# Two-layer attention and expert block on one core: the band mask of layer 0 moves from TensorE to VectorE and GpSimd

**Profile.** One profiled execution on the slowest core, in us unless ns is written; L12 is line 12 of the kernel. 1 busy time (PEld: TensorE's weight loads), 2 busy tenths in 40 slices (PEclk: granted clock), 3 DMA queues, 4 the chain that ended last, 5 costly groups with the idle time before them and its releaser, 6 DMA issues.

```text
span 742.8 us, 11535 instructions
## 1 busy us (share of the span) xinstructions
PE 599.8 (81%) x4183; PEld 306.1 (41%) x4183; DVE 436.3 (59%) x907; ACT 346.2 (47%) x757; POOL 111.9 (15%) x64
## 2 busy tenths in 40 slices
PE   0266698999999999476566988998989988889884
PEld 0144375565656556244222332333333333545442
DVE  4746553353535343334378877888887978675322
ACT  1132143333433333263130467776777766656761
POOL 3704700000000000721010000202020203030302
PEclk9957578999999999787555999999999999999997
DMA  8878433404040400108923202020202010000000
GB/s 259 288 145 220 123 56 53 65 14 69 13 69 17 61 14 11 48 14 196 306 85 105 38 5 43 2 46 1 47 0 48 0 40 8 13 7 12 16 7 15
DMA packets 64790, 47.97 MB, mean 65 GB/s; under 512 B 5787, under 2 KB 60699, under 8 KB 64609
## 3 DMA queue, kind: packets, MB, share of 16 engines
q1 hardware_dynamic: 63711, 45.13, 25.7%
q0 software_dynamic: 1024, 2.10, 1.0%
HBM read 28.86 MB, written 18.36 MB: 64 GB/s over the span
## 4 chain that ended last, share of the span: by engine, by line
PE 55%; DVE 19%; issue 9%; DMA 6%; ACT 5%; SPq 4%; another core or an unknown queue 2%; POOL 1%; POOLq 1%; ACTq 0%; DVEq 0%
PE PS L1379 10%; DVE mbuf L895 8%; PE PS L1415 7%; PE PS L1315 4%; PE PS L1430 3%; PE PS L1353 3%; PE PS L1342 3%; SPq L627 3%; PE PS L1304 3%; PE PS L1461 2%; PE PS L1345 2%; PE PS L1307 2%; ACT PT L1138 2%; PE PS L1453 2%; DVE xn_tok L806 2%
## 5 line engine op out<-in xcount | busy, mean ns | idle before, releaser
L895 DVE TENSOR_REDUCE mbuf<-PS 128x2 f32<-128x512 f32 (+1 forms) x384 | 222.3, 620 | 86.0 <-PE PS L1315 63.6
L1138 ACT ACTIVATE PT<-PS 128x512 f32<-128x512 f32 (+1 forms) x384 | 189.2, 544 | 93.2 <-PE PS L1345 44.8
L1379 PE MATMUL PS<-PT,V 128*32 128x160 f32 (+1 forms) x1024 | 92.1, 478 | 0.7 <-ACT PT L1138 0.7
L733 POOL TENSOR_TENSOR ms<-ms,halfneg 128x32 f32<-128x32 f32 x8 | 44.5, 5568 | 305.0 <-DVE ms L972 305.0
L1147 ACT COPY OT<-PS 128x256 f32<-128x256 f32 (+1 forms) x64 | 30.7, 479 | 85.8 <-PE PS L1379 78.4
L922 DVE SCALAR_TENSOR_TENSOR regB<-regB,PS 128x512 f32<-128x512 f32 x23 | 15.8, 688 | 82.1 <-PE PS L1416 82.1
L1304 PE MATMUL PS<-cb 128*128 128x320 bf16 x128 | 41.3, 331 | 15.2 <-issue 6.0
L1415 PE MATMUL PS<-regA,regB 128*128 x92 | 53.0, 658 | 0.5 <-issue 0.4
L1315 PE MATMUL PS<-xn_tok,xnT 50*128 50x256 bf16 x192 | 30.2, 312 | 22.0 <-DVE mbuf L895 18.8
L1389 PE MATMUL PS<-cf,OT 128*128 128x128 f32 x192 | 33.9, 286 | 16.5 <-ACT attn_tok L1163 7.6
L728 POOL DMA_INDIRECT regB<-Ys,posi x16 | 15.4, 960 | 208.1 <-DMA Ys<-regB 203.8
(11 more groups left out here) (180 smaller groups left out, 927.2 us busy)
## 6 DMA issues: line engine op xcount, KB each, us to landing
regA<-in_w SPq DMA_DIRECT2D x4, 1024.0 KB, 9.8
Q<-parts SPq DMA_DIRECT2D x8, 384.0 KB
K<-attn_tok SPq DMA_DIRECT2D x8, 384.0 KB
Qst<-Q SPq DMA_DIRECT2D x6, 384.0 KB
Kst<-K SPq DMA_DIRECT2D x6, 384.0 KB
regA<-in_w SPq DMA_DIRECT2D x4, 512.0 KB, 9.5
Q<-parts SPq DMA_DIRECT2D x8, 256.0 KB
K<-attn_tok SPq DMA_DIRECT2D x8, 256.0 KB
```

Of the source, the lines that this page charges most:

```text
L895: e.tensor_reduce(dst, bankA[s][:, 0:2 * w].rearrange("p (q n) -> p q n", q=2), AX.X, ALU.max).then_inc(out["A"], 1)
L1138: e.activation(pt[:, w * s:w * (s + 1)], bankB[s][:, 0:w], ACT.Exp).then_inc(out["B"], 1)
L1379: op = e.matmul(to, V[:, TPB * b + k, VW * h:VW * h + 32], rhs, start=k == 0, stop=k == 1, skip_group_check=True)
```

**Starting point.**

| | us |
|---|---|
| median of three runs (lowest, highest) | 743.39 (740.52, 743.52) |
| profiled execution, its span | 744.65, 742.8 |

**Reference program.**

```python
# layer 0: q, k, v from xn; head dimension 8, WINDOW = 32
scores = where(abs(key - query) <= 32, q @ k.T / sqrt(8), -inf)
attn = softmax(scores) @ v
x = x + attn + experts0(xn)          # top-1 of 8 experts, gated hidden layer
# layer 1: 32 half heads of dimension 4, no mask
w = softmax(q @ k.T / sqrt(4))
attn = (w[first half] - lam * w[second half]) @ v   # then a norm per head, and @ Wo
x = x + attn + experts1(xn1)         # top-2 of 8 experts, capacity 64
```

**Modification.**

- The mask matmuls of layer 0 go. In `first`, DVE adds the mask to the scores and takes the maximum in one instruction for each query tile, 160 columns, twice for each head. In `second` nothing is masked before the exponential; GpSimd afterwards writes zeros outside the band into PT with two affine selects for each unit (2 x 2 x 127 columns each, the second waiting on the first), and `values` waits for them.
- Heads of layer 0 lie in two row tiles from rows 0 and 64, half heads of layer 1 in four from rows 0, 32, 64 and 96; so stacks are loaded by twice the number of DMAs, onto twice the partitions and with half the columns.
- Each layer has three pairs of stacks of its own (layer 1's second and third over xn_tok and xnT). They are filled with -1 in Kst alone, four of them by DVE at the start, in place of the fills by GpSimd; the zeros in DRAM (Zd) and their loads into layer 1's Qst go. LEAD of layer 1 goes from 22 to 23 units.

```diff
-SCORE_ROWS = (66, 50)
+PARTS = (2, 4)
+ROWS = (TERMS * HD0, TERMS * HD1)
+MINUS_ONES = float(np.array([0xBF80BF80], np.uint32).view(np.float32)[0])
...
-LEAD = tuple(u + n for u, n in zip(UNITS, (4, 6)))
+LEAD = tuple(u + n for u, n in zip(UNITS, (4, 7)))
...
-def constants_masks():
+def band():
     p = np.arange(P)[:, None]
     c = np.arange(NX)[None, :]
-    mask = [np.where(np.abs(c - p) <= WINDOW, 0.0, -BIG), np.where(np.abs(c - WINDOW - p) <= WINDOW, 0.0, -BIG)]
-    parts = [np.eye(P), (p < np.arange(P)[None, :]), np.ones((P, P))] + mask
+    return [np.where(np.abs(c - p) <= WINDOW, 0.0, -BIG), np.where(np.abs(c - WINDOW - p) <= WINDOW, 0.0, -BIG)]
+
+
+def constants_bf16():
+    p = np.arange(P)[:, None]
+    parts = [np.eye(P), (p < np.arange(P)[None, :]), np.ones((P, P))]
...
-        say("fill_stacks")
...
-                    ("fill_stacks",) if (loaded + 2 * L) % 3 < 2 else ("refill",)) in said and (
-                    L == 0 or ("second", 0, UNITS[0] * (6 + loaded) - 1) in said) and (
+                    L == 0 or loaded == 0 or ("refill",) in said) and (
...
-        Qst = [sb(f"Qst{i}", [P, H, SEQ], BF16)[:, :, :] for i in range(2)]
-        Kst = [sb(f"Kst{i}", [P, H, SEQ], BF16)[:, :, :] for i in range(2)]
-        Qst.append(xnT[:, :].bitcast(BF16).rearrange("p (h n) -> p h n", h=H))
-        Kst.append(xn_tok[:, :, :].bitcast(BF16).rearrange("p t c -> p (t c)").rearrange("p (h n) -> p h n", h=H))
+
+        HB = H // 2
+        Qst = [[sb(f"Qst{i}", [P, HB, SEQ], BF16)[:, :, :] for i in range(3)], [sb("Qst3", [P, HB, SEQ], BF16)[:, :, :]]]
+        Kst = [[sb(f"Kst{i}", [P, HB, SEQ], BF16)[:, :, :] for i in range(3)], [sb("Kst3", [P, HB, SEQ], BF16)[:, :, :]]]
+        over_q = xnT[:, :].bitcast(BF16).rearrange("p (i h n) -> p i h n", i=2, h=HB)
+        over_k = xn_tok[:, :, :].bitcast(BF16).rearrange("p t c -> p (t c)").rearrange("p (i h n) -> p i h n", i=2, h=HB)
+        Qst[1] += [over_q[:, i, :, :] for i in range(2)]
+        Kst[1] += [over_k[:, i, :, :] for i in range(2)]
...
+                i, rows, pitch = b % 3, ROWS[L], P // PARTS[L]
                 e.wait_ge(terms[0], 48 * (4 * L + b // 2 + 1))
                 e.wait_ge(terms[1], 48 * (4 * L + b // 2 + 1))
-                e.wait_ge(stacks_set, 4 if i < 2 else 6)
-                at_ = attention_slots.index((L, b)) - 3
-                if at_ >= 0:
-                    before_L, before_b = attention_slots[at_]
-                    e.wait_ge(full["B"], 2 * use["B", ("second", before_L, UNITS[before_L] * (before_b + 1) - 1)] + 2)
-                for src, dst in ((Q6[L], Qst[i]), (K6[L], Kst[i])):
-                    for r in range(HALVES[L]):
-                        v = src[b // 2, :, :, b % 2, :].rearrange("t (d r h) n -> (t d) r h n", r=HALVES[L], h=H)[:, r, :, :]
-                        e.dma_start(dst[64 * r:64 * r + rows, :, :], v).then_inc(ld_stack[i], 16)
-                if L == 1 and b < 3:
-                    e.dma_start(Qst[i][rows:kA, :, :], Zd.rearrange("a b -> (a b)")[0:empty * H * SEQ].rearrange(
-                        "(r h n) -> r h n", r=empty, h=H)).then_inc(ld_stack[i], 16)
+                if L == 0 or i == 0:
+                    e.wait_ge(minus_set, 1)
+                else:
+                    e.wait_ge(refilled, 1)
+                if b >= 3:
+                    e.wait_ge(full["B"], 2 * use["B", ("second", L, UNITS[L] * (b - 2) - 1)] + 2)
+                for src, dst in ((Q6[L], Qst[L][i]), (K6[L], Kst[L][i])):
+                    for r in range(PARTS[L]):
+                        v = src[b // 2, :, :, b % 2, :].rearrange("t (d r h) n -> (t d) r h n", r=PARTS[L], h=HB)[:, r, :, :]
+                        e.dma_start(dst[pitch * r:pitch * r + rows, :, :], v).then_inc(ld_stack[L][i], 16)
...
-                Q = Qst[(b + 2 * L) % 3]
-                for r in range(HALVES[L]):
-                    e.dma_start(Q[64 * r + kA:64 * r + kA + 2, :, :], Mx[L][b, :, H * r:H * (r + 1), :]).then_inc(
-                        ld_max[i], 16)
+                for r in range(PARTS[L]):
+                    at_ = pitch * r + ROWS[L]
+                    e.dma_start(Qst[L][b % 3][at_:at_ + 2, :, :], Mx[L][b, :, HB * r:HB * (r + 1), :]).then_inc(ld_max[i], 16)
...
-            def fill_stacks():
-                for i in range(2):
-                    e.memset(Qst[i], 0.0).then_inc(stacks_set, 1)
-                    e.memset(Kst[i], -1.0).then_inc(stacks_set, 1)
...
-                e.memset(Qst[2], 0.0).then_inc(stacks_set, 1)
-                e.memset(Kst[2], -1.0).then_inc(stacks_set, 1)
+                e.memset(xn_tok[:, :, :], MINUS_ONES).then_inc(refilled, 1)
+
+            def second(L, n):
+                if L:
+                    return
+                me = "second", L, n
+                v = PT[pt_of[me] % N_PT][:, 0:4 * NX].rearrange("p (s k n) -> p s k n", s=2, k=2)
+                above, below = v[:, :, :, WINDOW + 1:], v[:, :, :, 0:P - 1]
+                e.wait_ge(out["B"], 2 * use["B", me] + 2)
+                e.affine_select(below, below, [[0, 2], [-WINDOW, 2], [1, P - 1]], ALU.is_ge, 0.0, base=WINDOW,
+                                channel_multiplier=-1).then_inc(below_cut, 1)
+                e.wait_ge(below_cut, n + 1)
+                e.affine_select(above, above, [[0, 2], [WINDOW, 2], [-1, P - 1]], ALU.is_ge, 0.0, base=-1,
+                                channel_multiplier=1).then_inc(cut, 1)
...
+            for k in Kst[0] + Kst[1][0:1]:
+                op = e.memset(k.bitcast(F32).rearrange("p h n -> p (h n)"), MINUS_ONES)
+            op.then_inc(minus_set, 1)
...
-                    dst = mbuf[i][:, :, (HEADS_A_UNIT[L] * u + s, H * s + u)[L]]
                     e.wait_ge(full["A"], 2 * use["A", ("first", L, n)] + s + 1)
-                    e.tensor_reduce(dst, bankA[s][:, 0:2 * w].rearrange("p (q n) -> p q n", q=2), AX.X, ALU.max).then_inc(
-                        out["A"], 1)
+                    if L == 0:
+                        for q in range(TPB):
+                            v = bankA[s][:, NX * q:NX * (q + 1)]
+                            op = e.tensor_tensor_reduce(v, v, bandf[:, NX * q:NX * (q + 1)], 1.0, -2 * BIG, ALU.add, ALU.max,
+                                                        mbuf[i][:, q, HB * s + u:HB * s + u + 1])
+                    else:
+                        dst = mbuf[i][:, :, HB * (2 * (u % 2) + s) + u // 2]
+                        op = e.tensor_reduce(dst, bankA[s].rearrange("p (q n) -> p q n", q=2), AX.X, ALU.max)
+                    op.then_inc(out["A"], 1)
...
-                Q, K, kA = Qst[i], Kst[i], SCORE_ROWS[L]
+                Q, K, w = Qst[L][b % 3], Kst[L][b % 3], (NX, SEQ)[L]
+                r0, col = ((0, u), (64 * (u % 2), u // 2))[L]
+                pitch, rows = P // PARTS[L], ROWS[L]
                 at_ = 2 * use["A", ("first", L, n)]
                 if u == 0:
-                    e.wait_ge(ld_stack[i], stack_total[L, b])
-                if L == 0:
-                    for s in range(2):
-                        h = 2 * u + s
-                        if at_:
-                            e.wait_ge(out["A"], at_ - 1 + s)
-                        e.matmul(bankA[s][:, 0:2 * NX], identb, maskb, start=True, stop=False, skip_group_check=True)
-                        for q in range(TPB):
-                            k0 = q * (SEQ - NX)
-                            op = e.matmul(bankA[s][:, NX * q:NX * (q + 1)], Q[0:kA, h, P * q:P * (q + 1)],
-                                          K[0:kA, h, k0:k0 + NX], start=False, stop=q == 1, skip_group_check=True)
-                        op.then_inc(full["A"], 1)
-                    return
-                alone = n < LEAD[1]
-                for r, q in [(0, 0), (0, 1), (1, 0), (1, 1)] if alone else [(0, 0), (1, 0), (0, 1), (1, 1)]:
+                    e.wait_ge(ld_stack[L][b % 3], stack_total[L, b])
+                alone = L == 1 and n < LEAD[1]
+                for s, q in [(0, 0), (0, 1), (1, 0), (1, 1)] if alone else [(0, 0), (1, 0), (0, 1), (1, 1)]:
                     if q == 0 and at_:
-                        e.wait_ge(out["A"], at_ - 1 + r)
-                    op = e.matmul(bankA[r][:, SEQ * q:SEQ * (q + 1)], Q[64 * r:64 * r + kA, u, P * q:P * (q + 1)],
-                                  K[64 * r:64 * r + kA, u, :], start=True, stop=True)
+                        e.wait_ge(out["A"], at_ - 1 + s)
+                    at_row, k0 = r0 + pitch * s, q * (SEQ - w)
+                    op = e.matmul(bankA[s][:, w * q:w * (q + 1)], Q[at_row:at_row + rows, col, P * q:P * (q + 1)],
+                                  K[at_row:at_row + rows, col, k0:k0 + w], start=True, stop=True)
...
+                    e.wait_ge(cut, units[-1][2] + 1)
+                else:
+                    e.wait_ge(out["B"], 2 * use["B", units[-1]] + 2)
...
-    o0 = np.arange(D).reshape(H, HD0).T.ravel()
-    o1 = np.arange(D).reshape(H, 2, HD1).transpose(2, 1, 0).ravel()
```

(110 more changed lines are left out.)

**Predicted.** The prediction took layer 0's attention to be bound by TensorE, busy for 183 of 190 us. Savings of 10 us at the start, 25 in layer 0 and 5 where layer 1 begins summed to 40, giving 704 us, in 683 to 732.

**After the run.** Run time went up by 2.7%.

The kernel became slower: 763.94 us (759.08 to 767.86) against 743.45 us, medians of ten executions, a ratio of 1.0272 with the interval 1.0232 to 1.0312. All ratios here are the record's estimates from executions in the chip's faster state, and differ by up to 0.6% from the quotient of the medians. The profiled execution has a span of 760.0 us against 742.8 us, and a mean granted clock of 0.806 against 0.889.

A forecast was written before the change was run, and what follows sets the result against it.

The forecast's parts named there:

- layer 1's steady part should hardly move: Layer 1 after its beginning: claimed to stay almost as it was, with no term in the 40 us sum.
- The start: Start of the kernel: scaling into xn_tok, 15.60 us on the chain, gets faster without GpSimd's fills; 10 us saved.
- Layer 0's tiles: Layer 0's attention, 110 to 300 us: removing the mask matmuls frees TensorE for 38 us, of which 25 are kept.
- The mask matmul: Layer 0's attention: each holds TensorE for 0.15 us, not its 0.31 us row; 256 of them are 38 us.
- I keep 25 of the 38 us: Layer 0: 25 us saved of the mask matmuls' 38, as `values` waits for selects and gathers share GpSimd.
- VectorE's masked maxima: Layer 0: two instructions of 160 columns for one of 320 add some 25 to 35 us on VectorE, which fits.
- The gather: Layer 0's end, 300 to 330 us: gathers share GpSimd with the selects, which adds time; no separate size given.
- The load of zeros: Where layer 1 begins: this load stands on the chain with 7.14 us; removing it saves 5 us.
- The way to the other side: Layer 0's selects: at twice 1156 ns, a unit costs GpSimd 4.7 us, total about 800 us; chance of slower 0.09.

**Why the prediction was wrong.**

The prediction was 704 us, faster, in 683 to 732 us; it came out 20.5 us slower than before, at 763.94 us. Its sum was 10 us at the start, 25 in layer 0 and 5 where layer 1 begins, with nothing for the rest of layer 1. By the two traces the start gave 10.8 us, layer 0 from its first expert tile to its last gather lost 1.6, the way to layer 1's first expert matmul lost 0.6, and layer 1 from there to its last `values` took 311.3 us in place of 285.1.

**The main cause: one unit more of LEAD in layer 1 (how far `first` runs ahead of `second`), which the prediction passed over with "layer 1's steady part should hardly move".** That number alone, put into the kernel before, gave 772.3 us and a ratio of 1.0395; put back in the changed kernel, it gave 746.38 us and 1.0008, so that the rest of the change together was worth nothing, where 40 us were forecast. LEAD does two things to the program order, and each was moved by itself. place_max, which turns the row maxima on TensorE, came between turn_out and turn_o, which turn the attention's output, on the same PSUM bank. So TensorE waited twice where it had waited once: 1.00 and 0.82 us at one sequence in the kernel before with the new LEAD, in place of 1.11 us. With place_max a slot later the changed kernel went from 1.0272 to 1.0096. And hidden1, the first weight matmul of layer 1's experts, changed places with two later expert matmuls (inner and result1), so that it waited up to 1.7 us at a time for VectorE to free its bank: that alone, in the kernel before, cost a ratio of 1.0191, and putting it back as well brought the changed kernel to 0.9933. So the two orders are worth 3.4% (1.0272 less 0.9933), some 25 us; without them the change, with its LEAD of 23, gains 5 us.

What the two orders cost is more than waiting. From first to last hidden1 the changed kernel's TensorE was idle for 11 us more, and the clock went from 1.00, the full 2.4 GHz throughout, to 0.91, with parts at 1.2 GHz: a matmul of hidden1 took up to 1222 ns, and up to 697 before. In the kernel before that stage was at 1.00, with the new LEAD at 0.95, and with LEAD 23 and both orders put back at 1.00 again. The Trainium skill, "TensorE: Matmul & The Clock Gate", section "A second HAM failure mode: psum-queue depth-cycling", describes a kernel in which brief idling between groups of matmuls, with PSUM banks used in turn, lets the clock fall and rise; the rows agree, with 0.91 where TensorE was idle for 23.1 us and 1.00 where it was for 11.8. How much is clock and how much waiting can be read from the kernel before with LEAD 23, alone and with both orders put back: of 22.1 us between the two (307.0 and 284.9 us from first hidden1 to last `values`), 10.0 are idle time of TensorE and 12.1 longer busy time on the same work, at a clock of 0.93 in place of 0.97. That is one profile of each, and no run held the clock.

**The start: right.** The scaling into xn_tok stood on the chain with 15.60 us while GpSimd filled the stacks, 1927 ns each. Without the fills it takes 341 ns; the first projection comes at 21.9 us in place of 34.1, and 10.8 us of that are left at the first expert tile. 10 us were forecast. No run took the fills out alone, but the trace of before shows both sides: the first two scalings, at 16.62 us, come ahead of the first fill at 17.78 and take 0.60 us together; beside the fills one took up to 3.61 us. The Trainium skill, "GPSIMD Engine Reference", section 8, says that GpSimd shares its SBUF interfaces with VectorE, with contention for some of VectorE's instructions (those in a 2-port mode or with two inputs from SBUF); the two durations agree with contention, and no row shows the mode.

**Layer 0's tiles: right in kind, mis-sized.** The mask matmul was counted at 0.15 us, its start-to-start, and not at its 0.31 us row. From the first tile's result to the last there were 146 of them, 22 us at 0.15 us each and 45 at 0.31; TensorE's busy time fell there from 162.3 of 165.5 us to 144.1 of 155.9, by 18 us, so the smaller count was the better one. What the row tiles alone did to that busy time was not separated. But its idle time rose from 3.2 to 11.8 us, so the time fell by 10 us alone, and by 7 over all tiles. With the layer 0 of before all tiles took 175.5 to 179.7 us in five profiled runs, with the new one 169.7 to 176.0, so the gain is about 6 us. The step that failed here is "I keep 25 of the 38 us". It put the give-back down to the selects; taking the selects out left the tiles at 170.6 us against 169.9. VectorE's masked maxima were not the surprise either: their busy time grew by 21 us (57.5 to 78.9), where 25 to 35 were forecast. TensorE's new waits there stand mostly ahead of the experts' matmuls, for VectorE and ScalarE. That the experts' sequence through these engines sets the pace now is read from the waits and was not tried by an experiment.

**The gather: named, and larger than thought.** Selects and gathers do share GpSimd there: 36.0 us became 43.0, and 30.8 without the selects, of which 5.6 us reach layer 1. With the tiles' 7 us, and 1.6 us more between the last tile and the first gather, layer 0's 25 us come to nothing.

**The load of zeros: wrong.** Its 7.14 us left the chain and nothing followed: last gather to first hidden1 took 107.3 and then 107.9 us. Something else took its place. The trace shows layer 1's projections, most of which lie there, slower: each matmul took 1057 ns or more, where the median was 879 ns before, and the clock from last gather to first hidden1 was 0.64 in place of 0.70. Whether that used up the gain was not tried.

**The way to the other side was the wrong one.** It was a select of twice 1156 ns; a select took 0.66 us.

**What stays open.** With both orders put back, layer 1 of the changed kernel still takes 293.3 us, first hidden1 to last `values`, against 284.9 us in the kernel before with the same LEAD and orders, at a clock of 0.91 in place of 0.97. The overlap of `first` and `second` in different row tiles isn't the reason: with LEAD 22, which has none, it took 296.3 us, with TensorE idle no longer than before (28.8 and 29.3 us) and busy for 267.5 us in place of 255.9. The fewer rows of each matmul, or the clock at which layer 1 starts (0.50 from 330 to 380 us in the changed kernel, 0.66 before), may be; neither was tried. Fewer rows don't by themselves keep the clock down: with LEAD 22 the changed kernel was at 1.00 from 470 to 610 us, and below the kernel before only ahead of that (0.79 against 1.00 from 430 to 470 us) and behind it.

**What to carry to other kernels.**

A constant that sets how far one stage runs ahead is a change of the program order: write out one period of every engine's order, before and after, and see which steps on one buffer have become neighbours, before counting on a stage to stay as it is. In a stage whose critical engine is TensorE, busy nearly throughout (141 of 153 us here), new waits of a microsecond can cost more than their length: here the granted clock was lower with them, and about half of the loss was longer busy time. Count an engine's work that was taken away as time only as far as the other engines' sequence through that stage has room.

**What the runs showed of the hardware.**

Two groups of score matmuls in different row tiles ran at the same time: in the changed kernel with LEAD 23, `second` lies in the tiles from rows 0 and 32 where `first` of the same slot lies in those from 64 and 96, or the other way round; they begin together, and the next matmul follows after 0.33 us; with both in the same tiles, in the kernel before, after 0.54 us (L1346 and L1353 are `second`, L1318 and L1315 `first`). From 519 us in the kernel after, and from 525 us in the kernel before:

```profile
519.41 0.28 PE L1346 MATMUL PS<-xnT,xn_tok 26*128 26x256 bf16 x2
519.42 0.28 PE L1318 MATMUL PS<-xn_tok,xnT 24*128 24x256 bf16 x2
...
519.74 1.12 PE L1457 MATMUL PS<-regA,regB 128*128 128x512 f32 x2
```

```profile
525.75 0.39 PE L1353 MATMUL PS<-Qst,Kst 52*128 52x256 bf16 x4
525.98 0.38 PE L1315 MATMUL PS<-Kst,Qst 50*128 50x256 bf16 x4
526.29 0.66 PE L1389 MATMUL PS<-cf,OT 128*128 128x128 f32 x4
```

That is 0.21 us for each of the 105 units at which both run (128 less the LEAD of 23), by estimate 22 us of TensorE. Little of it became time: the changed kernel took a ratio of 0.9933 with the overlap and the orders put back, and 1.0008 with LEAD 22, without it. The Trainium skill, "TensorEngine Tiling (Array Packing)", section "PSUM Bottleneck", says that tiling speeds up TensorE and not the evacuation of PSUM; the traces agree: from first to last hidden1, VectorE and ScalarE, which read the scores, were busy for 128.1 and 111.3 us before and for 128.1 and 111.4 us in the changed kernel.
